# Two routed layers, each cut into two halves of two batches, in one loop of 30 and of 78 slots

**Profiler page.** How to read it: one execution, slowest core, us unless ns; L and a number is a source line. 1 busy time by engine, 2 the same in 40 slices (tenths; PEclk the granted TensorE clock), 3 DMA queues, 4 the chain that set the end, 5 groups by cost and what they waited for, 6 DMA issues and landing times.

```text
span 698.1 us, 9715 instructions
## 1 busy us (share of the span) xinstructions
PE 456.0 (65%) x2682; PEld 365.5 (52%) x2682; DVE 341.5 (49%) x1162; ACT 241.4 (35%) x634; POOL 208.4 (30%) x267
## 2 busy tenths in 40 slices
PE   0945876799627895450699896065369999986070
PEld 0933556598515685320388885033257676774050
DVE  1343445464336673530344342244476667856856
ACT  0001100365315561100366564023236565653123
POOL 4010126100163117775000001776342125523002
PEclk9975555799958995555899998557668999997555
DMA  6399931122380001111033332111000000000001
GB/s 187 80 385 356 407 130 43 49 62 63 104 269 16 1 1 46 42 53 49 26 96 106 95 99 68 53 46 39 21 16 1 1 1 0 1 1 0 0 2 60
DMA packets 58969, 53.68 MB, mean 77 GB/s; under 512 B 11458, under 2 KB 45203, under 8 KB 58788
## 3 DMA queue, kind: packets, MB, share of 16 engines
q1 hardware_dynamic: 54820, 44.67, 19.9%
q0 software_dynamic: 4096, 8.40, 3.9%
HBM read 24.20 MB, written 28.84 MB: 76 GB/s over the span
## 4 chain that ended last, share of the span: by engine, by line
PE 46%; DVE 17%; issue 12%; ACT 7%; DVEq 5%; POOL 4%; another core or an unknown queue 4%; DMA 3%; SPq 1%; ACTq 0%; POOLq 0%
PE bank L1785 7%; PE bank L1772 7%; PE bank L1658 6%; PE bank L1674 3%; PE bank L1663 3%; ACT xn L1311 3%; PE bank L1531 2%; POOL rstd L481 2%; PE bank L1646 2%; DVE stats L599 2%; PE bank L1736 2%; PE bank L1764 1%; PE bank L1592 1%; DMA h_sb<-rowbuf 1%
## 5 line engine op out<-in xcount | busy, mean ns | idle before, releaser
L1399 ACT ACTIVATE r<-bank,b 128x128 f32<-128x128 f32 x224 | 68.1, 366 | 29.0 <-PE bank L1772 28.3
L493 POOL DMA_INDIRECT rowbuf<-h_sb,slots x64 | 62.3, 974 | 33.4 <-issue 17.8
L1785 PE MATMUL bank<-wall,r 128*128 x448 | 69.5, 288 | 1.3 <-ACT r L1399 1.1
L480 POOL TENSOR_SCALAR nmr<-mv 128x4 f32<-128x4 f32 x32 | 8.0, 249 | 192.4 <-DVE veps L606 188.0
L1646 PE MATMUL bank<-ident,xn 128*128 128x128 f32 x64 | 13.6, 350 | 73.7 <-ACT xn L1311 73.5
L1785 PEld LDWEIGHTS bank<-wall,r 128*128 128x128 f32 x448 | 58.4, 196 | 5.3 <-issue 2.9
L504 POOL DMA_INDIRECT vZ<-rowbuf,slots x40 | 38.9, 972 | 73.6 <-DMA rowbuf<-h_sb 62.3
L1772 PE MATMUL bank<-on,e_sb 128*128 128x128 f32 x352 | 54.1, 284 | 6.5 <-ACT on L1392 2.2
L1033 DVE TENSOR_TENSOR h_sb<-bank,b2all 128x128 f32<-128x128 f32 x88 | 25.5, 290 | 53.8 <-PE bank L1785 53.6
L1772 PEld LDWEIGHTS bank<-on,e_sb 128*128 128x128 f32 x352 | 46.8, 197 | 8.4 <-issue 4.6
L1311 ACT ACTIVATE xn<-x,nmr,rstd 128x128 f32<-128x128 f32 x64 | 26.3, 482 | 70.1 <-POOL nmr L483 42.3
(11 more groups left out here) (262 smaller groups left out, 934.9 us busy)
## 6 DMA issues: line engine op xcount, KB each, us to landing
rowbuf<-zero SPq DMA_DIRECT2D x17, 1024.0 KB, 13.6
wall<-in_w SPq DMA_DIRECT2D x4, 2048.0 KB, 16.8
h_sb<-rowbuf SPq DMA_DIRECT2D x88, 64.0 KB, 1.8
rowbuf<-h_sb SPq DMA_DIRECT2D x88, 64.0 KB, 1.6
x<-in_x SPq DMA_DIRECT2D x4, 256.0 KB, 3.7
rowbuf<-h_sb,slots POOLq DMA_INDIRECT x64
b2all<-in_L_ffn_b SPq DMA_DIRECT2D x1, 1024.0 KB
out<-h_sb SPq DMA_DIRECT2D x4, 256.0 KB, 2.3
```

The lines of the kernel that those rows point to most:

```text
L493: nc.gpsimd.indirect_dma_start(rowbuf[0:MOE[l][0] * REGION * P], bass.IndirectOffsetOnAxis(slots[:, k * T + t:k * T + t + 1], 0), tile_of( ...
L1399: i = a.activation(hT[:, (u % 2) * 512 + c * P:(u % 2) * 512 + (c + 1) * P], bank[2 + u % 2][:, c * P:(c + 1) * P], ACT.Relu, bias=b1[l][: ...
L1785: y = mm(bank[6 + u % 2][:, 0:P], hT[:, (u % 2) * 512 + c * P:(u % 2) * 512 + (c + 1) * P], wall[:, bass.ds(e * n + (WHALF + c * P), P)], ...
```

**Old kernel.**

| what | value |
|---|---|
| median of 3 runs | 703.07 us (702.1 to 704.04) |
| the profiled execution, its time and its span | 699.91 us, 698.1 us |
| mean granted TensorE clock | 0.768 of full speed |
| PE (TensorE matmul) busy | 456.0 us, 65% |
| DVE (VectorE) busy | 341.5 us, 49% |
| ACT (ScalarE) busy | 241.4 us, 35% |
| POOL (GpSimd) busy | 208.4 us, 30% |

**Task.**

```python
# layer 1: 8 experts, the best one, hidden size 512
top_idx = argmax(x @ gate_w.T + gate_b + expert_bias)
out = relu(x @ w1[top_idx] + b1[top_idx]) @ w2[top_idx] + b2[top_idx]
# layer 3: 16 experts, the best three, hidden size 256, their gates normalised
raw_gate = softmax(x @ gate); gate_topk = top3(raw_gate) / sum(top3(raw_gate))
out = sum_e gate_topk[e] * (relu(x @ W1[e] + b1[e]) @ W2[e] + b2[e])
```

**Change tried.**

- Batches 0 and 1 form one half, 2 and 3 the other. Each half has its own DRAM buffer, regions of 8 tiles for each expert, and its own list of tiles. A half needs at most 15 slots in layer 1 and 39 in layer 3, so the loop has 30 and 78.
- The first 15 (39) slots wait for the first half's list and scatters alone on SyncE, ScalarE and TensorE; VectorE waits for both lists.
- The first half is gathered when its slots are stored. Batches 0 and 1 are added and their statistics taken inside the loop, at slots 25 and 28 (layer 1), and from slots 60 and 72 (layer 3). Batches 2 and 3 follow in the periods of the next attention layer.
- The loop reads the list in windows of 5 (13) slots in place of 8, and 6 tiles of `xs` and `ys` are in flight in place of 8.
- The weights of attention layer 4 are prepared before batch 1 is routed, in other banks, and those of layer 6 inside layer 3's loop.

```diff
-GT = 4
+GT = 3
 BODY = 2 * GT
-SLOT_TILES = {l: -(-(T * TOPK[l] + MOE[l][0] - 1) // BODY) * BODY for l in MOE}
+HALF = {l: (T * TOPK[l] // 2 * P + MOE[l][0] * (P - 1)) // P for l in MOE}
+SLOTS = {l: 2 * HALF[l] for l in MOE}
+WINDOW = {1: 5, 3: 13}
...
-        rowbuf = nc.dram_tensor("rowbuf", (NR * P, D), F32, kind="Internal").ap()
+        rowbuf = [nc.dram_tensor(f"rowbuf{h}", (NR * P, D), F32, kind="Internal").ap() for h in range(2)]
...
+                at = []
+                for s in range(SLOTS[l] + BODY):
+                    if s < SLOTS[l]:
+                        if s in (0, HALF[l]):
+                            sp.wait_ge(s_es, lists[l] + 1 + s // HALF[l])
+                        if s % WINDOW[l] == 0:
+                            at.extend(tiles_of(s, WINDOW[l]))
+                        if s in (0, HALF[l]):
+                            sp.wait_ge(s_sc_x[s // HALF[l]], scattered[l])
+                        if s >= BODY:
+                            sp.wait_ge(s_xt, tb + s - BODY + 1)
+                        tile_load(s // HALF[l], at[s], s % BODY)
+                    if s >= BODY:
+                        sp.wait_ge(s_yb, tb + s - BODY + 1)
+                        tile_store((s - BODY) // HALF[l], at[s - BODY], s % BODY)
...
             def gather(l, b, part):
-                if b == 0 and part == 0:
+                if b in (0, 2) and part == 0:
+                    stored = (tile_before[l] + HALF[l] * (b // 2 + 1)) // GT
                     for r in range(2):
-                        pool.wait_ge(s_ys[r], 16 * GT * (tile_before[l] + SLOT_TILES[l]) // BODY)
+                        pool.wait_ge(s_ys[r], 16 * GT * ((stored + 1 - r) // 2))
+                if l == 3 and b == 0 and part == 0:
+                    pool.wait_ge(s_sc_x[1], scattered[3])
...
             gating(1, 2)
+            slot_list(1, 0)
             route(1, 2)
             gating(1, 3)
             route(1, 3)
-            slot_list(1)
+            slot_list(1, 1)
...
-                dve.wait_ge(s_es, 1 if l == 1 else 2)
+                dve.wait_ge(s_es, lists[l] + 2)
...
+                    if s in (25, 28):
+                        b = (s - 25) // 3
+                        add_experts(1, b)
+                        stats_of(norm_no(2, b), b)
                 else:
-                    if s in (4, 12):
-                        gate_weights((s - 4) // 8)
+                    if s in (4, 26):
+                        gate_weights(s // 26)
+                    if 8 <= s < 14:
+                        prepare(6, s - 8)
+                    if s == 22:
+                        v.copy_predicated(cap6[:, :], mask_u8[:, :], neg3[:, :])
+                    for b, at in enumerate((60, 72)):
+                        if s == at:
+                            dve.drain()
+                            dve.wait_ge(s_gat[b], landed[3])
+                        if at <= s < at + 3:
+                            add_expert(b, s - at)
+                        if s == at + 3:
+                            stats_of(norm_no(4, b), b)
...
             gating(3, 1)
+            for stage in range(6):
+                prepare(4, stage)
+            route(3, 1)
             period(2, 20)
-            route(3, 1)
+            slot_list(3, 0)
             for b in (2, 3):
                 gating(3, b)
                 route(3, b)
-            slot_list(3)
-            for l in (4, 6):
-                for stage in range(6):
-                    prepare(l, stage)
-            v.copy_predicated(cap6[:, :], mask_u8[:, :], neg3[:, :])
+            slot_list(3, 1)
             moe(3)
```

More of the change, by code:

```diff
@@ L40 @@
 T = B * W
-GT = 4
+GT = 3
 BODY = 2 * GT
-SLOT_TILES = {l: -(-(T * TOPK[l] + MOE[l][0] - 1) // BODY) * BODY for l in MOE}
+HALF = {l: (T * TOPK[l] // 2 * P + MOE[l][0] * (P - 1)) // P for l in MOE}
+SLOTS = {l: 2 * HALF[l] for l in MOE}
+WINDOW = {1: 5, 3: 13}
 RING = 4
-LATE = (1, 5, 8)
-REGION = T
+ADDED = {2: {3: 2, 7: 3}, 4: {5: 2, 8: 3}}
+TURNED = {2: {0: 1, 4: 2, 8: 3}, 4: {0: 1, 5: 2, 8: 3}}
+REGION = T // 2
+HALF_TILES = {l: REGION * MOE[l][0] + 16 for l in MOE}
 GRID = 16
@@ L269, in build @@
         s_b2l = sem("s_b2l")
-        s_sc_x = sem("s_sc_x")
+        s_sc_x = [sem(f"s_sc_x{h}") for h in range(2)]
         s_xs = [sem(f"s_xs{r}") for r in range(2)]
@@ L314, in build @@
         moe_before = {1: 0, 3: 4}
-        tile_before = {1: 0, 3: SLOT_TILES[1]}
-        gather_before = {1: 0, 3: 16 * T * TOPK[1]}
+        tile_before = {1: 0, 3: SLOTS[1]}
+        scattered = {1: 8 * T * TOPK[1], 3: 8 * T * (TOPK[1] + TOPK[3])}
+        lists = {1: 0, 3: 2}
+        zeroed = {1: 5, 3: 9}
         landed = {1: 16 * W * TOPK[1], 3: 16 * W * (TOPK[1] + TOPK[3])}
@@ L434, in _ @@
                 if l == 1:
[L435 to L452, removed]
+                    for h in range(2):
+                        for i in range(zeroed[1], zeroed[3]):
+                            clear(3, h, i)
+                at = []
[13 more added lines that the diff above has]
+                        tile_store((s - BODY) // HALF[l], at[s - BODY], s % BODY)
             for b in range(B):
@@ L524, in _ @@
             power(8)
-            gather(1, 2, 0)
-            gather(1, 2, 1)
             power(9)
-            gather(1, 3, 0)
-            gather(1, 3, 1)
+            for b in (2, 3):
+                gather(1, b, 0)
+                gather(1, b, 1)
             for n in range(10, 14):
@@ L538, in _ @@
                     scatter(3, b, part)
-            gather(3, 0, 0)
-            gather(3, 0, 1)
-            gather(3, 1, 0)
+            for b in range(2):
+                gather(3, b, 0)
+                gather(3, b, 1)
             power(16)
-            gather(3, 1, 1)
+            power(17)
+            add_bo(0)
             gather(3, 2, 0)
-            power(17)
+            add_bo(1)
             gather(3, 2, 1)
@@ L549, in _ @@
             gather(3, 3, 1)
-            for b in range(3):
-                add_bo(b)
+            add_bo(2)
             power(19)
@@ L993, in period @@
                     normalise(l, (t - 3) // 2)
[L994 to L1001, removed]
+                if l in ADDED and t in ADDED[l]:
+                    b = ADDED[l][t]
+                    add_experts(l - 1, b)
+                    stats_of(norm_no(l, b), b)
                 if l == 6 and t == 1:
@@ L1007, in period, with add_expert @@
                     stats_of(norm_no(l + 1, b), b)
+            def add_expert(b, k):
+                for w in range(W):
+                    t = b * W + w
+                    v.scalar_tensor_tensor(tile_of(x, t), tile_of(yg[3][b], w * TOPK[3] + k), gk[:, k * T + t:k * T + t + 1],
+                                           tile_of(x, t), ALU.mult, ALU.add)
+                dve.drain()
             def add_experts(l, b):
-                K = TOPK[l]
                 dve.drain()
@@ L1014, in add_experts @@
                 if l == 1:
-                    i = v.tensor_tensor(tile_of(x, b, S), tile_of(x, b, S), yg[1][b], ALU.add)
+                    v.tensor_tensor(tile_of(x, b, S), tile_of(x, b, S), yg[1][b], ALU.add)
                 else:
[L1017 to L1024, removed]
+                    for k in range(TOPK[l]):
+                        add_expert(b, k)
             def moe(l):
@@ L1039, in weight, with window @@
                     v.tensor_copy(w1s[l][s % RING], wall[:, bass.ds(e * n, n)]).then_inc(s_wc, 1)
-                def body(i):
-                    experts = v_loads(es_late[0:1, bass.ds(i * BODY, BODY + 4)], E)
-                    if i == 0:
+                def window(at):
+                    experts = v_loads(es_late[0:1, bass.ds(at, WINDOW[l] + 4)], E)
+                    if at == 0:
                         weight(0, experts[2])
                         weight(1, experts[3])
[L1046 to L1049, removed]
+                    for i in range(WINDOW[l]):
+                        s = at + i
+                        if s + 2 < SLOTS[l]:
+                            weight(s + 2, experts[i + 4])
                         if s >= 2:
[L1051 to L1054, removed]
+                            if (s - 2) % GT == 0 and s >= BODY + 2:
+                                dve.wait_ge(s_ys[(s - 2) % BODY // GT], 16 * GT * ((tb + s - 2) // BODY))
+                            add_bias(s - 2, (s - 2) % BODY, experts[i])
+                        if s % 2:
                             dve.drain()
@@ L1063, in moe @@
                     dve.wait_ge(s_b2l, 32)
-                dve.wait_ge(s_es, 1 if l == 1 else 2)
[L1065 to L1071, removed]
+                dve.wait_ge(s_es, lists[l] + 2)
+                for at in range(0, SLOTS[l], WINDOW[l]):
+                    window(at)
+                experts = v_loads(es_late[0:1, bass.ds(SLOTS[l], 2)], E)
+                for s in (SLOTS[l] - 2, SLOTS[l] - 1):
+                    add_bias(s, s % BODY, experts[s + 2 - SLOTS[l]])
```

(140 more changed lines are left out.)

89 lines of the change are left out of this document (47 added, 42 removed).

**Predicted.** Routed layers were taken as hardly overlapping GpSimd scatters, a TensorE-paced slot loop and GpSimd gathers. 33 - 40 - 14 + 3 + 2 = -16 us, from 703 to 687 us; 669 to 704 us in 8 of 10 cases.

**Effect.** The edit cost 5.7% of the run time.

The changed kernel takes 740.39 us in the median of 10 runs (736.38 to 747.85); the kernel before takes 700.15 us in 10 runs beside them (693.9 to 704.04). The ratio is 1.0571, with a 95% interval of 1.0524 to 1.0617: 40 us slower. The profiled execution took 738.65 us (span 736.9 us), that of before 699.91 us (span 698.1 us).

The account below looks back on a forecast made before the run.

Parts of the forecast that it names:

- The loop would pass the gathers at its own pace: Slot loops of layers 1 and 3: gathers of batches 0 and 1 run inside them and add nothing to the sum.
- the plain case: Slot loops: indirect DMAs beside them cost nothing, so the terms sum to -16 us, 687 us; chance of faster 0.8.
- the strongest way to slower: Layer 3's loop: the long wait comes with the indirect DMAs, 22 us, without the earlier start: 723 us; chance of slower 0.12.
- Layer 3's loop would start 14 us earlier, since it waits for half the scatters: Ahead of layer 3's loop: it begins after half the scatters, taking 14 of 25 us; VectorE's 22.54 us wait may stay.
- Windows of 5 and 13 slots in place of 8 cost nothing: List reads in the loops of layers 1 and 3: the prediction has no term for the window size.
- Both drains would go, 40 us: Behind the loops of layers 1 and 3: drains of 18 and 22 us removed, up to 40 us saved.
- 20 more slots for 33 us: Loops of layers 1 and 3: 6 slots at 2.2 us and 14 at 1.4 us add 33 us.
- The gathers of batches 2 and 3 would be hidden beside attention: Behind the loops: these gathers lie beside the next attention's first periods and should be hidden.
- Layer 1 would start no earlier: Start of layer 1's loop: no gain, since its second list must be ready too.
- the 3 us for the first list: Ahead of layer 1's loop: making the first list delays the routing by an estimated 3 us.
- Work moved into the loops for 2 us: Inside the loops: preparing layer 6 and adding experts costs an estimated 2 us more than it frees outside.

**Why the prediction was wrong.**

The prediction was 687 us, 16 less than before, in a range of 669 to 704 us; the kernel takes 740.39 us, 40 more. Its sum was 33 us for 20 more slots, −40 for the two drains (the stretches behind the loops in which GpSimd gathers and TensorE has no work), −14 for an earlier start of layer 3's loop, 3 for layer 1's first list and 2 for work moved into the loops; gathers beside a loop stood in it at nothing. The main cause of the loss is that GpSimd's back-to-back indirect DMAs hold up the other engines, and that the change puts such a train into layer 3's loop: with its 24 gathers left out the kernel took 716.68 us, 24 us less. Reads of the slot list into registers, when they start off a multiple of four values, cost a further 18 us: with windows that start at such multiples (aligned windows) it took 722.76 us. With aligned windows and the gathers spaced one for each slot it took 703.33 us, equal to the kernel before (ratio 1.0016, interval 0.9956 to 1.0076).

- **The loop would pass the gathers at its own pace: failed.** This is the step that decided. The sum took the plain case, in which indirect DMAs cost the slot loop nothing, although the trace of before showed VectorE waiting 22.54 us beside layer 3's scatters for no instruction of the program. That wait was for a TensorE product that had ended at 306.72 us and whose semaphore update came at 331.94 us. Beside the 24 gathers TensorE's updates come up to 19 us after the work, and 36 us hold 11.61 us of TensorE work, 32%; without the gathers the updates come after 0.01 us, and the same stretch has 80%. The case was named as the strongest way to slower, at 22 us and 723 us in all; its size was right (24 us measured), its chance of about one in eight was too small, and the 17 us beyond 723 us are as much as the list reads cost. That it is not the traffic was shown by direct DMAs of the same bytes, back to back: 716.87 us, no stall. Spacing the indirect gathers, with nothing left out, took 723.6 us, so what costs is mostly that they come back to back. Whether it takes the indirect form, or the longer time that GpSimd works on each (1.25 us against 0.53 us for a direct DMA), stays open.
- **Layer 3's loop would start 14 us earlier, since it waits for half the scatters: failed.** From the first score matmul of the attention ahead of it to the loop's first output it is 8.5 us shorter, although six stages of weight preparation also left that stretch. The semaphores let the loop go, but the scatters of the second half, back to back, hold the engines: VectorE waits 14.05, 7.08 and 8.35 us on the way to the loop. With aligned windows, spaced gathers and these scatters left out, the same three waits are 3.55, 0.51 and 0.81 us, the loop's first output comes 23 us earlier, and the kernel took 678.77 us, 24.5 us less than with them, or 19 us when each is set against the kernel before on its own chip. So these scatters keep back a gain larger than the 14 us that the sum took.
- **Windows of 5 and 13 slots in place of 8 cost nothing: not thought of.** The diff shows the numbers. In the trace of before SyncE reads 8 values from starts at multiples of eight in 0.52 to 0.73 us; but ScalarE reads 8 values from starts one later, in 1.7 to 2.0 us, so the price could have been read there. Now each read of 13 values from a start that is no multiple of four takes SyncE 2.7 us, ahead of its tile loads, and VectorE's reads take up to 4.0 us. With windows that start at multiples of four alone the kernel took 722.76 us.
- **Both drains would go, 40 us: right, and larger.** From a loop's last output to the next attention's first scores it was 20.1 and 30.4 us, and is now −0.3 us in both layers: −51 us.
- **20 more slots for 33 us: about right by the trace of before.** Taken from first to last output, its slots take 46.8/23 = 2.04 us and 80.0/63 = 1.27 us, so 6 and 14 more make 30 us.
- **The gathers of batches 2 and 3 would be hidden beside attention: in the sum, yes.** From the next attention's first scores to the end it is 9.5 us shorter. Gathers run beside its first 28 us in both kernels, and TensorE works 18.21 us of them before and 15.84 us now.
- **Layer 1 would start no earlier:** right, its first output came 0.1 us later; the 3 us for the first list did not show.
- **Work moved into the loops for 2 us: too little, and not taken apart.** Layer 3's loop is 83 us longer: some 29 us vanish with the gathers left out, 19 us with aligned windows, 18 us are 14 slots at 1.27 us, and about 17 us are left. Beside the preparation of layer 6 and the expert additions, TensorE's waits for loaded tiles stand in it: 3.0 us before, 14.8 us with aligned windows and spaced gathers. Six tiles in flight in place of eight may be their cause; that was not tried alone. Layer 1's loop is 24.4 us longer: six slots make 12 us and the reads 5 us, and in what is left its own 8 gathers stand, beside which VectorE waits 8.36 us for no instruction of the program; that was not tried alone either.

The clock does not start the loss, but may add to it. Over layer 3's loop the granted clock is 0.84 in place of 0.98 before, and TensorE is busy 153 ns for each matmul in place of 131 (109.56 us for 715, layer 6's preparation among them, and 73.58 us for 561). It is lowest, 0.62, in the stretch beside the gathers, where TensorE waits. How much of the 17 us that are left it makes was not taken apart.

**What to carry to other kernels.**

Before you overlap a train of indirect DMAs with compute, look at what the other engines do beside such a train now: a wait that the profile puts down to no instruction, and that lies beside the train, can come along to wherever the train is moved. Take waits of that kind into the sum at full size, and space the indirect DMAs over the loop: in the spaced run at most three came in a row, with pauses between. When a loop reads its indices from memory in windows, keep the window's start a multiple of four values on every engine that reads, and look at each engine's reads in the trace.

**What the runs showed of the hardware.**

- An indirect DMA takes GpSimd 0.95 us, and a train has one for each 1.25 us. Beside the train of 24 gathers TensorE's semaphore updates were recorded up to 19 us after the modelled ends of its matmuls, in program order, and VectorE and ScalarE began on the results, where they were free, within 0.2 us of the update; results passed from ScalarE to TensorE, or from VectorE to SyncE, came within about 0.3 us. When the train was over, the four updates still out came within 0.16 us. Beside layer 3's scatters most of SyncE's register instructions took 0.70 us each, against 0.01 to 0.05 us elsewhere. The DMA engines were not busy (0.25), and the queue had no backlog: each gather's first packet ran 1.6 to 1.7 us after the gather's start, at the train's beginning as at its end. Beside direct DMAs of the same bytes TensorE's updates came after 0.01 us, and it was busy 78%, as without any gather (80%). What inside the chip is shared was not found.
- The Trainium skill, "SBUF — State Buffer", section "SBUF: two separate sides", tells of a trap the other way round: VectorE's two-port operations keep GpSimd from writing DMA descriptors. Here GpSimd kept its pace of 1.25 us and the others waited, ScalarE and SyncE among them; no run here shows the page's case.
- A list read of 13 values took SyncE 1.03 us from a start that is a multiple of four and 2.7 us from another (207 ns for a value), TensorE 1.2 and 3.3 us, and VectorE, for 17 values, 1.4 and 3.9 us. In the kernel before, ScalarE took 1.7 to 2.0 us for 8 values from a start one behind a multiple of eight.
- The Trainium skill, "Runtime: NRT & Kernel Launch", section "Instruction fetch mechanics", puts a register load at about 200 ns for each register, even in bulk. SyncE's unaligned reads agree (207 ns); its aligned ones do not: 8 values took 0.52 us, and 13 took 1.03 us, four values in little more than the time of one.
